# Expert products of a mixture of experts, done as two halves of 64 stationary columns

## The diff under test

Gate and up, and the first down product, of each tile become two products: the first takes stationary columns 0 to 63 and writes partitions 0 to 63 of the result, the second takes columns 64 to 127 and writes partitions 64 to 127. The second reads its moving weights from a fixed buffer (`own_gu`, `own_d`, one for each tile of a pair), into which VectorE copies them from the ring. The semaphore `wt` now counts three copies for each pair, and `gu_copied` counts the new gate and up copies. A semaphore of `constants` is handed on to `ssm_kernels`, which lists it with those it has in use (left out below).

```diff
@@ -1397,6 +1397,7 @@
 
 
     I2 = I - P
+    LO = P // 2
     with ExitStack() as ctx:
         def sb(name, shape):
             return ctx.enter_context(nc.sbuf_tensor("e_" + name, shape, F32))
@@ -1413,6 +1414,8 @@
         h = sb("h", [P, 2 * I])
         hTr = [sb(f"hT{i}", [P, (1 + i) * P]) for i in range(2)]
         w_b = sb("wb", [P, D])
+        own_gu = [sb(f"own_gu{i}", [P, FT, 2 * I]) for i in range(2)]
+        own_d = [sb(f"own_d{i}", [P, D]) for i in range(2)]
         y = [sb(f"y{i}", [P, D]) for i in range(2)]
         pX = [pb(f"pX{i}") for i in range(2)]
         pG = [pb(f"pG{i}") for i in range(2)]
@@ -1420,6 +1423,7 @@
         pY = [pb(f"pY{i}") for i in range(2)]
 
         wt = sem("wt")
+        gu_copied = sem("gu_copied")
         x_in = [sem(f"x_in{i}") for i in range(2)]
         y_out = [sem(f"y_out{i}") for i in range(2)]
         x_turned, xT_ready, gu_done, silu_ready, h_ready, h_turned, hT_ready, y_done, y_ready = map(
@@ -1479,9 +1483,12 @@
                 need = pe.value_load(tile_need[0:1, bass.ds(j, 1)], min_val=64, max_val=64 * E)
                 ring = ring_of(j)
                 pe.wait_ge(w_loaded, need)
+                pe.wait_ge(gu_copied, j + 1)
                 pe.wait_ge(xT_ready, j + 1)
                 for k in range(FT):
-                    mm = pe.matmul(pG[r][:, 0:2 * I], xT[r][:, k, :], w_gu[:, bass.ds(ring * FT + k, 1), :],
+                    pe.matmul(pG[r][0:LO, 0:2 * I], xT[r][:, k, 0:LO], w_gu[:, bass.ds(ring * FT + k, 1), :],
+                              start=(k == 0), stop=(k == FT - 1))
+                    mm = pe.matmul(pG[r][LO:P, 0:2 * I], xT[r][:, k, LO:P], own_gu[r][:, k, :],
                                    start=(k == 0), stop=(k == FT - 1))
                 mm.then_inc(gu_done, 1)
 
@@ -1505,11 +1512,12 @@
                 down_first(r, ring)
 
             def down_first(r, ring):
-                pe.matmul(pY[r][:, :], hTr[r][:, 0:P], w_d[:, bass.ds(ring * 2, 1), :], start=True, stop=False)
+                pe.matmul(pY[r][0:LO, :], hTr[r][:, 0:LO], w_d[:, bass.ds(ring * 2, 1), :], start=True, stop=False)
+                pe.matmul(pY[r][LO:P, :], hTr[r][:, LO:P], own_d[r][:, :], start=True, stop=False)
 
             def down_ends(n, ring):
 
-                pe.wait_ge(wt, n + 2)
+                pe.wait_ge(wt, n * 3 + 2)
                 pe.matmul(pY[0][:, :], hTr[1][0:I2, P:2 * P], w_d[0:I2, bass.ds(ring * 2 + 1, 1), :],
                           start=False, stop=True).then_inc(y_done, 1)
                 pe.matmul(pY[1][:, :], hTr[1][I2:P, P:2 * P], w_b[I2:P, :], start=False, stop=True).then_inc(y_done, 1)
@@ -1520,6 +1528,7 @@
                 turn_h(i * 2 + 1, 1)
                 turn_x(b, 1, i + 1)
                 rings = [ring_of(i * 2 + r) for r in range(2)]
+                pe.wait_ge(wt, i * 3 + 4)
                 for r in range(2):
                     down(i * 2 + r, r, rings[r])
                 gate_up(b, 1)
@@ -1541,6 +1550,7 @@
             turn_h_second()
             turn_x(more * 2 + 1, 1, more)
             rings = [ring_of(more * 2 + r - 2) for r in range(2)]
+            pe.wait_ge(wt, more * 3 + 1)
             pe.wait_ge(hT_ready, more * 2)
             pe.wait_ge(y_ready, more * 2)
             for r in range(2):
@@ -1550,6 +1560,7 @@
             turn_h(more * 2, 0)
             turn_h(more * 2 + 1, 1)
             rings = [ring_of(more * 2 + r) for r in range(2)]
+            pe.wait_ge(wt, more * 3 + 4)
             for r in range(2):
                 down(more * 2 + r, r, rings[r])
             down_ends(more + 1, rings[0])
@@ -1615,14 +1626,32 @@
                 ring = dve.value_load(tile_slot[0:1, bass.ds(j, 1)], min_val=0, max_val=RING - 1)
                 dve.tensor_copy(w_b[I2:P, :].unsqueeze(1), w_d[I2:P, bass.ds(ring * 2 + 1, 1), :]).then_inc(wt, 1)
 
+            def copy_gu(j, r):
+                need = dve.value_load(tile_need[0:1, bass.ds(j, 1)], min_val=64, max_val=64 * E)
+                ring = dve.value_load(tile_slot[0:1, bass.ds(j, 1)], min_val=0, max_val=RING - 1)
+                dve.wait_ge(w_loaded, need)
+                dve.tensor_copy(own_gu[r][:, :, :], w_gu[:, bass.ds(ring * FT, FT), :]).then_inc(gu_copied, 1)
+
+            def copy_d(j, r):
+                ring = dve.value_load(tile_slot[0:1, bass.ds(j, 1)], min_val=0, max_val=RING - 1)
+                dve.tensor_copy(own_d[r][:, :].unsqueeze(1), w_d[:, bass.ds(ring * 2, 1), :]).then_inc(wt, 1)
+
             def both(p, last=False):
                 if not last:
+                    copy_gu(p * 2 + 2, 0)
                     copy_x(p * 2 + 2, 0)
                 hidden(p * 2 + 1, 1)
+                dve.wait_ge(y_done, p * 2)
+                for r in range(2):
+                    copy_d(p * 2 + r, r)
                 copy_h(p * 2, 0)
                 copy_w(p * 2 + 1)
                 copy_h(p * 2 + 1, 1)
-
+                if not last:
+                    copy_gu(p * 2 + 3, 1)
+
+            for r in range(2):
+                copy_gu(r, r)
             copy_x(0, 0)
             ternary_ends()
             hidden(0, 0)
```

More of the change, by code:

```diff
@@ L35, with ssm_kernels @@
 TWICE = 2
-def ssm_kernels(nc, hT, ident, A_cols, A_left, B_in, C_in, log_dt, cls_tok, slots_d, regions_d, w, after):
-    used = []
+def ssm_kernels(nc, hT, ident, A_cols, A_left, B_in, C_in, log_dt, cls_tok, slots_d, regions_d, zeroed, w, after):
+    used = [zeroed]
     with ExitStack() as ctx:
@@ L2350, in constants @@
 def constants(nc, ident, mean_w):
+    zeroed = nc.alloc_semaphore(name="const_zeroed")
     with ExitStack() as ctx:
-        zeroed = ctx.enter_context(nc.semaphore("const_zeroed"))
         block = ctx.enter_context(nc.Block())
@@ L2362, in _ @@
                                pattern=[[-1, P]], channel_multiplier=1)
+    return zeroed
 def tower(nc, a, out):
@@ L2380, in tower @@
         xs = dram("xs", [2 * ST, MT])
-        constants(nc, ident, mean_w)
+        zeroed = constants(nc, ident, mean_w)
         with ExitStack() as mixer:
             w = MambaWeights(nc, mixer)
-            ssm_kernels(nc, hT, ident, a["A_cols"], a["A_left"], a["ssm_B"], a["ssm_C"], a["log_dt"], a["cls_tok"], slots, regions,
+            ssm_kernels(nc, hT, ident, a["A_cols"], a["A_left"], a["ssm_B"], a["ssm_C"], a["log_dt"], a["cls_tok"], slots, regions, zeroed,
                         w, lambda sp: w.load(sp, a))
```

## The program it belongs to

```python
def body(acc, expert):
    gw, uw, dw, e = expert                       # [I, H], [I, H], [H, I]
    w_tok = jnp.sum(jnp.where(sel == e, rw, 0.0), axis=-1)
    h = jax.nn.silu(x @ gw.T) * (x @ uw.T)
    y = h @ dw.T
    return (acc + w_tok[:, None] * y, None)
```

## Where the time went without the edit

| What | Value |
|---|---|
| Time, median of 2 runs | 2751.86 us |
| Span of the profiled execution | 2776.9 us |
| TensorE matmul busy | 2368.1 us (85%) |
| VectorE busy | 1936.8 us (70%) |
| Gate and up passes (L1484) | 656, busy 229.3 us, mean 493 ns |
| Time of the expert products in the span | 1750.4 to 2152.2 us |

### Its profile

One profiled execution on the slowest core, in us unless ns is written; L12 is line 12 of the kernel. 1 busy time (PEld: TensorE's weight loads), 2 busy tenths in 40 slices (PEclk: granted clock), 3 DMA queues, 4 the chain that ended last, 5 costly groups with the idle time before them and its releaser, 6 DMA issues. The chain is left out here.

```text
span 2776.9 us, 49104 instructions
## 1 busy us (share of the span) xinstructions
PE 2368.1 (85%) x17113; PEld 2025.7 (73%) x17114; DVE 1936.8 (70%) x2914; ACT 1426.3 (51%) x3548; POOL 1210.4 (44%) x768
## 2 busy tenths in 40 slices
PE   6999997788888888888888763999999779989987
PEld 6999997788788888888788663455555467777765
DVE  7667436999999999999999855333333377777553
ACT  3332447888888888888888511111111133333432
POOL 2300003666666666666666655011110355555330
PEclk9998998999999999999999955999999988989987
DMA  5910000000000000000000064367764221111000
GB/s 208 414 66 1 1 1 32 32 32 33 32 33 32 33 32 33 32 33 33 32 32 32 1 208 140 119 203 272 235 204 158 77 62 46 33 46 33 9 9 16
DMA packets 68130, 213.79 MB, mean 77 GB/s; under 512 B 12736, under 2 KB 18112, under 8 KB 65088
## 3 DMA queue, kind: packets, MB, share of 16 engines
q1 hardware_dynamic: 27680, 100.68, 10.6%
q0 software_dynamic: 28416, 88.64, 9.8%
q10 hardware_dynamic: 11808, 21.50, 2.0%
HBM read 134.15 MB, written 76.62 MB: 76 GB/s over the span
## 5 line engine op out<-in xcount | busy, mean ns | idle before, releaser
L873 POOL TENSOR_TENSOR m_hs<-m_hs,m_BC 128x1040 f32<-128x1040 f32 x256 | 619.1, 2418 | 383.3 <-DVE m_hs L986 383.3
L794 ACT ACTIVATE m_dA<-m_dt,m_A 128x128 f32<-128x128 f32 x2048 | 614.4, 393 | 186.5 <-DVE m_hs L986 110.4
L669 PE MATMUL m_py<-m_hs,ident 128*128 128x130 f32 x4096 | 536.0, 286 | 139.2 <-POOL m_hs L873 139.0
L986 DVE TENSOR_TENSOR_SCAN m_hs<-m_dA,m_own 128x1040 f32<-128x1040 f32 x256 | 592.9, 2316 | 37.8 <-ACT m_dA L794 25.1
L669 PEld LDWEIGHTS m_py<-m_hs,ident 128*128 128x128 f32 x4096 | 503.2, 199 | 158.2 <-POOL m_hs L873 156.2
L971 DVE TENSOR_TENSOR m_own<-m_BC,m_own 128x1040 f32<-128x1040 f32 x256 | 318.6, 1245 | 18.0 <-DVE m_own L943 3.9
L621 PE MATMUL m_pw<-m_xg,m_w_in 128*128 128x130 f32 x2048 | 272.7, 294 | 47.3 <-DVE m_xc L934 34.7
L621 PEld LDWEIGHTS m_pw<-m_xg,m_w_in 128*128 128x128 f32 x2048 | 264.2, 209 | 50.9 <-DVE m_xc L934 37.7
L1484 PE MATMUL e_pG<-ew_gu,e_xT 128*128 x656 | 229.3, 493 | 14.9 <-DMA ew_d<-in_down_w 8.8
L1461 POOL DMA_DIRECT2D ex<-regions x80 | 43.0, 538 | 367.8 <-PE e_pX L1475 345.4
L1484 PEld LDWEIGHTS e_pG<-ew_gu,e_xT 128*128 128x128 f32 x656 | 120.2, 193 | 113.7 <-issue 48.5
(11 more groups left out here) (299 smaller groups left out, 4235.5 us busy)
## 6 DMA issues: line engine op xcount, KB each, us to landing
m_BC<-xs SPq DMA_DIRECT2D x16, 2080.0 KB, 9.9
slots<-a_zero POOLq DMA_DIRECT2D x48, 512.0 KB, 38.1
ew_gu<-in_gate_up_w SPq DMA_DIRECT2D x32, 768.0 KB
slots<-e_y ACTq DMA_DIRECT2D x82, 256.0 KB, 6.3
ex<-regions POOLq DMA_DIRECT2D x80, 256.0 KB, 3.0
regions<-a_zero POOLq DMA_DIRECT2D x16, 512.0 KB, 26.1
ew_d<-in_down_w SPq DMA_DIRECT2D x32, 256.0 KB
ew_d<-in_down_w SPq DMA_DIRECT2D x64, 128.0 KB
```

The lines of the kernel that those rows point to most:

```text
L669: mm = pe.matmul(py[k % 2][:, 0:MT], ident[:, :], hs[u % NB][:, n, :], start=False, stop=(half == 1 and n == HN - 1))
L794: act.activation(images(dA[u % NB][:, n, :])[:, :, 1:TOK], images(dt[b][:, k, :])[:, :, 1:TOK], ACT.Exp, scale=A[:, at:at + 1]).then_inc(d ...
L873: pool.tensor_tensor(hs[u % NB][:, :, :], hs[u % NB][:, :, :], BC[b][:, ST + half * HN:ST + (half + 1) * HN, :], ALU.mult).then_inc(prod_r ...
L986: dve.tensor_tensor_scan(hs[u % NB][:, :, :].rearrange("p n t -> p (n t)"), dA[u % NB][:, :, :].rearrange("p n t -> p (n t)"), bu, 0.0, AL ...
```

## Measured

The kernel now needs 3.0% more time.

The changed kernel takes 2834.43 us (2832.47 to 2836.40, 2 runs) against 2751.86 us: 82.6 us slower, a ratio of 1.0297 with a 95% interval of 1.0276 to 1.0319.

The account below looks back on a forecast made before the run. The prediction took TensorE to bound the expert stage. It put halves at 62 us and copies at 5 us, discounted the 62 for about 53 us in all, and forecast 2805 us, range 2748 to 2880.

Parts of the forecast that it names:

- TensorE is the bound: In the expert stage, between 1950 and 2050 us, TensorE is busy for 97.29 of 100 us, VectorE for 32.43.
- the stream saves nothing: Gate and up, first down products: each 64-column half streams as many columns as the whole; wholly abreast, TensorE time stays the same.
- Halves run abreast as badly as the 64-row products: Gate and up, first down products: 1.20 times the time, 0.76 us a tile, 62 us over 82 tiles, then discounted.
- the 64-row products: Second down products, two over 64 rows: two 512-column passes abreast take 1.13 us, where one full product takes 0.94.
- The VectorE copies cost 5 us: Only the second tile's copy stands ahead of the turned input's copy; longer down products partly cover its delay, leaving 5 us.
- the second tile's copy brings some 0.3 us a pair: In VectorE's queue, ahead of the turned input's copy: it can bring some 0.3 us a pair, partly covered by down products.
- the 0.97 us between the turned input and its products: Before the change, the turned input's copy ends at 1990.97, 0.97 us before its products start.
- The copies fit into VectorE's idle time: Added copies, 1.27 us each for gate and up and 0.42 us each for down, 3.4 us a pair, fit VectorE's idle time.

## Review

### Why the prediction was right on the side and the range, and wrong on the cause

The main cause of the 82.6 us: the copy of gate and up weights for the second tile of each pair stands in VectorE's in-order queue ahead of the product of silu and up and of the copy of the turned input, and it is preceded by two reads into registers that leave VectorE idle for 0.9 to 1.6 us. TensorE, which was busy for 97 us in 100, then waits 1.5 us a pair. With nothing moved but those two reads the kernel took 2781.74 us instead of 2834.43; with that one copy left out, 2781.26 us. Against the runs of the kernel before that stand beside each, the surplus falls from 82.6 to 26.3 and 25.8 us. Within the stage of the expert products, from the first to the last gate and up product, the account closes: it grew by 70.6 us, of which TensorE's idle time before gate and up is 49 us (64.1 against 14.9), and the halves alone, with no copies in the loop, lengthen it by 21.7 us. The other 12 us of the 82.6 lie outside the stage and stay open.

- **TensorE is the bound, and the stream saves nothing: right.** Two halves of 64 columns ran abreast, a pass every 0.32 us, and their busy time was 231 us against 229.3 us for the whole products.
- **Halves run abreast as badly as the 64-row products, 1.20 times, 62 us, discounted to some 48: wrong in mechanism, and twice too large.** This is the first step that failed. Once under way the halves lose nothing. With no copies in the loop, halves alone cost 23.0 us (ratio 1.0077, 1.0056 to 1.0098), and the timeline, of a run that still made the down copies, shows them in pieces of 0.05 to 0.15 us around the changes between whole products and halves: a pair took 10.32 us against 9.81. The 64-row products that the forecast went by are only two passes long, the first and the last of their form, so their 1.13 us held the change of form as well as the overlap, and should not have been scaled up to eight passes. The Trainium skill, TensorEngine Tiling (Array Packing), Key Properties, says that tiles run independently and that a change of the tiling mode drains TensorE; the trace agrees with the first (starts 0.01 us apart), and the 0.5 us a pair fit the second.
- **The VectorE copies cost 5 us: wrong, and the largest miss.** The step was the sentence that the second tile's copy brings some 0.3 us a pair. It counted only the copying, at an estimated 1.27 us, which even took 0.96 us. It left out the reads of the tile's counter and ring place. The row for the copy of the second down weights that the prediction used carried them already: 41 copies of 424 ns, and 23.0 us idle before them ended by "issue", 0.56 us for one read. Two reads give over 1.1 us, ahead of the 0.96 us of copying. Nor were the 0.97 us between the turned input and its products all slack: in all 41 pairs of the changed kernel the products start 0.26 us after that copy ends, which leaves 0.7 us. So the copying alone overran it: with whole products, all the copies and the two reads moved to the head of the round, the kernel was still 17.3 us slower than before.
- **The copies fit into VectorE's idle time: true and beside the point.** The copy for the first tile has the same length and the same reads and costs nothing that can be told (halves with this gate and up copy alone took 2781.26 us, without any gate and up copy 2780.30), since it stands where VectorE waits for TensorE anyway.
- **The total.** 2805 us was forecast, 2834.43 us measured, inside the range of 2748 to 2880 us. That it fell inside is in part luck: an overestimate of the halves (48 for 23 us) made up for part of an underestimate of the copies (5 for 49 us in the stage, nearly 60 by the timed runs).

### What to carry to other kernels

A copy is priced by when its queue can issue it, not by its busy time: add the register reads, look at the idle time marked "issue" before the nearest operation that reads one, and ask what stands behind it in the same queue that a bound engine waits for. Read registers early, where the engine waits for something else. And splitting a product into halves that run abreast can at best equal the whole, less what each change of form costs, so it needs another reason.

### What was not expected of the hardware

- Reading one value into a register on VectorE's queue takes 0.51 us of records (308 ns for the load, 183 and 23 ns for what follows it), and 0.69 us from one read to the next. The copy just ahead of it, 0.42 us long, hides a part here; the rest shows as an idle VectorE (1.26 us in the pair shown).
- Such a read can be far longer, on several engines at once: from 1974.3 to 1976.1 us of the run with whole products and the reads moved, one took 1.54 us on TensorE's queue, one 1.47 on VectorE's and one 1.09 on GpSimd's, against a median of some 0.3. Why is open.
- The idle time from these reads was put down to a transfer of weights in 27 of its cases in the profile; moving the reads made it vanish with the wait for the transfer unchanged. The releaser that a profile names is inferred, and it can be a transfer that ended before the wait.
- Halves of 64 columns stream as fast as whole products in float32: 0.32 us for 384 columns, 0.43 us for 512 (1987.53 to 1987.96 in the trace of the changed kernel), at a granted clock of 1.00, the 2.4 GHz level. The first pass after a change takes about 0.05 us longer (0.37 and 0.48 us).
- VectorE copied 1,536 float32 columns in 0.96 us, 0.63 ns a column, against 0.83 ns a column for 512 (424 ns): a longer copy is cheaper by the column.
